# Matmuls whose result nobody reads, placed among the first row-maximum matmuls of the attention

### What is the reference?

```python
q = q * cos + _rotate_half(q) * sin
k = k * cos + _rotate_half(k) * sin
scores = jnp.einsum('bhqd,bhkd->bhqk', q, k) / math.sqrt(hd)
scores = jnp.where(causal[None, None], -jnp.inf, scores)
attn = jax.nn.softmax(scores, axis=-1)
attn_out = jnp.einsum('bhqk,bhkd->bhqd', attn, v)
...
x = x + attn_out
h = _layer_norm(x, ln2_g, ln2_b)
h = jax.nn.gelu(h @ W1 + b1, approximate=False) @ W2 + b2
...
out = jnp.einsum('tei,eih,te->th', hidden, Wd, cw)
```

### What was edited?

Matmuls of kind "W" enter TensorE's list: ident by w1_sb, all 128 rows and columns of the array, written into po, which no one reads before the first X overwrites it. Four of 512 columns stand ahead of the first maximum (step -4); one of 128 columns follows each maximum of the steps below 0 (16 in step -4, six in step -2), and, in step 0, each maximum after which the list of the step has an even length.

```diff
+BUSY_FROM = 1
+FILL = 4
...
         items, last = [], None
+        if p == min(maxima):
+            items += [("W", (-n, W)) for n in range(FILL)]
...
             if waiting:
                 maximum()
+                if p < 0 or (p < BUSY_FROM and len(items) % 2 == 0):
+                    items.append(("W", (len(items), P)))
...
                     if kind == "X":
                         values(args[0])
+                    if kind == "W":
+                        pe.matmul(po[:, 0:args[1]], ident[:], w1_sb[:, 0:args[1]], start=True, stop=True)
```

### Where does the old version spend its time?

The page is one execution under the profiler, slowest core; times in us unless marked ns, Lnnn a source line. Parts: engine busy times, 40 slices in busy tenths (PEclk is TensorE's granted clock), DMA queues, the critical chain, the costliest instruction groups (busy, mean ns, idle before and its releaser), DMA issues.

```text
span 862.1 us, 14695 instructions
## 1 busy us (share of the span) xinstructions
PE 784.5 (91%) x4688; PEld 450.3 (52%) x4688; DVE 637.8 (74%) x1260; ACT 529.3 (61%) x1055; POOL 202.0 (23%) x292
## 2 busy tenths in 40 slices
PE   1579899999999999999999997886999999999997
PEld 1246344544445444354343432655776776776774
DVE  2898889788897888878888530568877777777776
ACT  2313656687787877878777786332555555556553
POOL 5356010202101021110110102868012013013012
PEclk9855999999999999999999999895999999999998
DMA  4000000000000000000000000320000000000001
GB/s 105 0 1 1 1 1 1 2 1 1 2 1 2 2 1 1 1 2 2 1 2 1 1 1 16 111 76 25 1 0 1 0 0 0 0 0 0 0 0 49
DMA packets 15031, 8.88 MB, mean 10 GB/s; under 512 B 4128, under 2 KB 14848, under 8 KB 14976
## 3 DMA queue, kind: packets, MB, share of 16 engines
q1 hardware_dynamic: 12768, 7.39, 3.1%
q10 hardware_dynamic: 2208, 0.80, 0.4%
HBM read 7.14 MB, written 1.05 MB: 9 GB/s over the span
## 4 chain that ended last, share of the span: by engine, by line
PE 75%; DVE 10%; issue 6%; ACT 5%; POOL 1%; DVEq 1%; DMA 1%; SPq 0%; ACTq 0%; POOLq 0%
PE ps L1064 17%; PE ps L996 16%; PE ps L1170 9%; PE ps L1139 5%; PE ps L1141 5%; PE ps L1140 5%; PE ps L1035 5%; ACT probs L651 3%; PE ps L1048 3%; DVE mpart L801 3%; PE ps L1051 3%; PE ps L1096 2%; PE ps L1160 2%; PE ps L1052 1%; PE ps L1089 1%
## 5 line engine op out<-in xcount | busy, mean ns | idle before, releaser
L801 DVE TENSOR_REDUCE mpart<-ps 128x1 f32<-128x512 f32 (+3 forms) x640 | 347.7, 604 | 70.0 <-PE ps L1053 39.2
L651 ACT ACTIVATE probs<-ps 128x512 f32<-128x512 f32 (+3 forms) x640 | 298.4, 540 | 99.9 <-PE ps L1064 98.6
L1064 PE MATMUL ps<-qmT,kz 64*128 64x512 f32 (+3 forms) x640 | 218.5, 423 | 14.3 <-ACT probs L651 10.6
L1064 PEld LDWEIGHTS ps<-qmT,kz 64*128 64x128 f32 x640 | 99.7, 188 | 171.0 <-ACT probs L651 144.1
L1048 PE MATMUL ps<-kz,qT 64*128 64x512 f32 x384 | 155.9, 474 | 1.7 <-DVE mpart L801 0.2
L996 PE MATMUL ps<-probs,vg 128*32 128x512 f32 (+3 forms) x1280 | 151.5, 546 | 2.5 <-POOL probs L517 1.6
L927 DVE TENSOR_TENSOR h_lo<-hexp,h_hi 128x512 fp32r<-128x512 f32 (+1 forms) x108 | 89.4, 830 | 27.1 <-ACT h_hi L675 27.1
L687 ACT ACTIVATE gate<-ps 128x512 f32<-128x512 f32 (+1 forms) x108 | 63.8, 594 | 60.7 <-PE ps L1141 60.7
L944 DVE TENSOR_TENSOR hexp<-gate,ps 128x512 f32<-128x512 f32 (+1 forms) x108 | 74.1, 687 | 34.1 <-PE ps L1141 19.8
L578 POOL TENSOR_TENSOR acc<-acc,ye 128x512 f32 x36 | 46.6, 1293 | 210.4 <-DVE ye L936 209.0
L517 POOL TENSOR_SCALAR_AFFINE_SELECT probs<-probs 128x512 f32<-128x512 f32 x64 | 40.6, 635 | 232.3 <-ACT probs L651 232.3
(11 more groups left out here) (142 smaller groups left out, 925.5 us busy)
## 6 DMA issues: line engine op xcount, KB each, us to landing
wgu<-in_L_ffn_Wg SPq DMA_DIRECT2D x9, 176.0 KB, 2.3
wgu<-in_L_ffn_Wu SPq DMA_DIRECT2D x9, 176.0 KB, 2.5
wdn<-in_L_ffn_Wd SPq DMA_DIRECT2D x9, 128.0 KB, 2.5
x_in<-in_L_attn_x SPq DMA_DIRECT2D x4, 256.0 KB, 4.6
out<-attn SPq DMA_DIRECT2D x4, 256.0 KB, 2.5
w_sb<-in_L_attn_W ACTq DMA_DIRECT2D x2, 256.0 KB, 5.1
wdn<-in_L_ffn_Wd SPq DMA_DIRECT2D x9, 48.0 KB, 2.5
wqkv_sb<-in_L_attn_Wqkv ACTq DMA_DIRECT2D x1, 192.0 KB, 3.6
```

Of the source, the lines that this page charges most:

```text
L651: act.activation(probs[k % NPS][:, h, off:W], sT[(k * G + h) % NB][:, 0:W - off], ACT.Exp, scale=SCALE).then_inc(exp_done, 1)
L801: v.tensor_reduce(out=mpart[j % 2][:, i, h, c:c + 1], in_=spot((kind, args))[:, 0:reading], axis=AX, op=ALU.max).then_inc(mx_free, 1)
L1064: pe.matmul(sT[(n["S"] - 1) % NB][:, 0:W - off], kz[rows_of(h), g % 2, h % 2, b * P:(b + 1) * P], queries("R", (g, s))[rows_of(h), off:W], ...
```

### How long did it take before?

| | before |
|---|---|
| median of 3 runs | 866.0 us (864.65 to 866.06) |
| profiled execution, its own time | 864.14 us |
| its span | 862.1 us |
| TensorE busy | 784.5 us (91%) |
| VectorE busy | 637.8 us (74%) |
| ScalarE busy | 529.3 us (61%) |
| chain that ended last | TensorE 75%, VectorE 10%, issue 6%, ScalarE 5% |

### What happened to the run time?

Run time went up by 3.4%.

The changed kernel takes 895.08 us (890.47 to 898.22, six runs) where the kernel before took 865.72 us (864.51 to 866.12, six runs): 1.0336 times as long, 95% interval 1.0304 to 1.0368, some 29 us slower. The profiled execution is the slowest of the six, 898.22 us, with a span of 896.2 us, so a comparison of the two profiles shows some 5 us more than the medians do.

The account below looks back on a forecast made before the run. The prediction took VectorE to pace most maxima, waiting for TensorE only in three gaps. A cost of 4.3 us against a gain of 4.7 made nearly a draw, a little faster: 865.2 us, range 861 to 871.5.

Parts of the forecast that it names:

- a cost of 4.3 us: Steps below 0 and step 0: first reduction slips under 2 us, 16 narrow matmuls add 1.5, about ten in step 0 add 1.
- a gain of 4.7: VectorE's waits for TensorE between 57.6 and 91.2 us: an earlier full clock wins 4.7 us of nearly 5.8.
- the price of a narrow matmul: Added 128-column matmul after a maximum: two float32 passes, about 0.25 us at full clock.
- The 16 first rounds, priced at 8.4 us: One narrow matmul after each of 16 first maxima: TensorE about 8.4 us against VectorE's 6.6, so 1.5 us more.
- the eleven of step 0, priced at 1 us: Step 0: about ten narrow matmuls were claimed to add 1 us.
- the full clock, once up, would last: From 52 to 90 us, half clock before: added matmuls could bring the full clock some 30 us earlier.
- the way to slower: Clock late or falling in steps 1 and 2: last two gaps' gains go, about 870 us; never rising, about 878; slower 0.33.
- VectorE's share of the argument: Maxima between 57.6 and 91.2 us: mostly paced by VectorE, so a faster clock wins nearly only its 5.8 us of gaps.
- its three gaps: VectorE's waits for TensorE between 57.6 and 91.2 us, around transposes, scores or the first X: 1.05, 1.45, 3.32 us.
- The second gap: Second of VectorE's three waits for TensorE between 57.6 and 91.2 us: 1.45 us, to shrink with a faster clock.
- The largest: Last of VectorE's three waits for TensorE between 57.6 and 91.2 us: 3.32 us, its gain lost if the clock falls.
- the wide matmuls fit where TensorE waits: Four wide ones from 53.3 us end near 59.2; TensorE idles until 57.9, so VectorE's first reduction slips under 2 us.

### Why was the prediction wrong?

The main cause of the 29 us is the place and form of the 33 narrow matmuls: each uses all 128 rows of the array and stands between maxima that use 64. With the narrow ones alone the kernel took 891.4 us; with the four wide ones alone 868.4 us against 866.3 of before, no difference that the runs can tell; with the narrow ones unchanged but issued in a row behind each step's maxima 875.2 us; and with the narrow ones between the maxima but on 64 rows 868.0 us. A second cause makes it worse: during the alternation the clock fell to half at 63 us and stayed there beyond 120 us. Half clock by itself costs little here, as the kernel before ran the same maxima at 0.50 and VectorE set their pace.

The forecast was nearly a draw, a cost of 4.3 us against a gain of 4.7. The step that failed is the price of a narrow matmul: about 0.25 us at full clock, taken from passes that run back to back. Issued in a row it did cost that, 0.27 us. Between two maxima at full clock, a round with the smallest maximum took 0.77 us, where TensorE needs 0.71 us for two such rounds if the narrow matmul has 64 rows. At half clock a round with a maximum of 512 columns took 1.45 us, and still 1.24 us when the narrow matmul had only 8 columns; VectorE needs 0.61 us. The 16 first rounds, priced at 8.4 us, took 20.4, ten of them at half clock. The six narrow ones of step -2 had no term in the sum, and their rounds took 8.5 us where VectorE needed 3.7; the eleven of step 0, priced at 1 us, cost 8.9.

The cost is thus mostly not the columns but that a matmul on 128 rows and its neighbours on 64 do not overlap: in the changed kernel, at half clock, a narrow matmul's first weight load starts only as the maximum ends, 0.44 us after the load before it was over, and a maximum's only as the narrow matmul ends, 0.22 us after, while on 64 rows a narrow matmul's weights load during the maximum. The Trainium skill, page "TensorEngine Tiling (Array Packing)", section "Key Properties", says that a change of tiling mode, not just of tile, drains TensorE; the 0.77 against 0.71 us for two and the late weight loads agree with it. On 64 rows a maximum and a narrow matmul can also run side by side (both records start at 71.34 us in that kernel), and no run here splits that gain from the late loads.

The second step that failed: the full clock, once up, would last; a fall was taken up only as the way to slower, at about 870 us. The full clock came at about 56 us, and it fell about 63 us with TensorE busy 4.00 us of every 4. That the wide matmuls brought it is not shown: with the wide ones alone the granted clock was 0.97 from 54 to 55 us, as the first of them began, and with the narrow ones alone 1.00 from 54 to 57 us, both behind 16 transposes without a pause. Nor are the narrow ones needed for the fall: with the wide ones alone the clock was back at 0.50 from 61 us.

What the fall costs can be sized: with narrow matmuls of 256 columns the clock stayed at full level through step 0, which then ended 18.9 us later than before. Those 128 more columns cost 0.21 us a round there (0.99 against 0.77 us), 7 us in 33 rounds, so an estimate for 128 columns at full clock is 12 us; at half clock it was 29.9. By this estimate, from one profile of each kernel, some 12 us of the loss in these steps would stand with a full clock too, and the other 18 come from alternating at half clock. About 5 us more were lost behind step 3 in the profiled execution, where the clock was below full most of the time until about 150 us; why it rose for good later than before was not tried.

The gain of 4.7 us did not come either, in any kernel. VectorE's share of the argument held: its 13 reductions of step 0 take 6.67 us at either clock. But with full clock up to 75 us, in the kernel with 64-row narrow matmuls, only the first of its three gaps shrank, from 1.05 to 0.24 us, and the 16 first reductions took 0.8 us more than with the wide matmuls alone (7.33 against 6.53). The second gap, 1.45 us before, was still 1.20 us in the kernel with 256 columns, where the clock was full. The largest, 3.32 us before, was 3.64 with 64-row narrow matmuls: by then the clock had fallen, as the way to slower had said of steps 1 and 2; no run has it at full clock.

Two slips in the forecast's sum decided nothing: for the first maxima TensorE's 8.4 us less VectorE's 6.6 is 1.8 and not the 1.5 taken, and 866.0 with 4.3 added and 4.7 taken off is 865.6 and not 865.2.

What was right: the wide matmuls fit where TensorE waits (the first reduction slipped by 0.4 us with them alone), VectorE bounds the stretch before the change, and a delay there reaches the end.

### What carries over to other kernels?

Full-array matmuls added to keep TensorE busy cost least in the form of their neighbours (868.0 us here) or in one run of their own (875.2), and most between neighbours of another form (895.1); price them between those neighbours, not from a back-to-back stream. None of these kernels was faster than before (866 us). Before adding any, look for the engine that sets the pace: at full clock VectorE's reductions were no faster, so little was to be won. A full clock that stands when a stretch begins need not last in it: here it fell within about 7 us of its rise, in maxima alone as among narrow matmuls of 8 or 128 columns.

### What did the runs show of the hardware that was not expected?

A TensorE that is busy all the time by its row can be at half clock, and can fall to it: 4.00 us of 4 from 64 to 68 us at 1.2 GHz, right behind a stretch at 2.4 GHz, in rounds of 64-row and 128-row matmuls. The Trainium skill, page "TensorE: Matmul & The Clock Gate", part 1, has activity release the throttle; the rise behind transposes and wide matmuls without a pause agrees, but a full busy row alone did not hold the clock.

More work per round was not slower: with 256 columns in each narrow matmul the kernel took 1.020 times as long as before, with 128 columns 1.034, with 8 columns 1.025 (the first and the last on one chip, two runs each, their intervals overlapping). Only the first kept the full clock through step 0.
